# A different order for the first attention's prologue: one unit's row maxima ahead of the stream instead of two

**Profiler page.** One profiled execution on the slowest core, in us unless ns is written; L12 is line 12 of the kernel. 1 busy time (PEld: TensorE's weight loads), 2 busy tenths in 40 slices (PEclk: granted clock), 3 DMA queues, 4 the chain that ended last, 5 costly groups with the idle time before them and its releaser, 6 DMA issues.

```text
span 1243.1 us, 17983 instructions
## 1 busy us (share of the span) xinstructions
PE 1170.2 (94%) x6664; PEld 638.8 (51%) x6664; DVE 769.7 (62%) x1372; ACT 602.4 (48%) x874; POOL 622.5 (50%) x457
## 2 busy tenths in 40 slices
PE   5899999999999999999999968899999998999997
PEld 3454544445544445444455435466656653665564
DVE  6666666556656566655666537777867770456455
ACT  2245654545654445554455523385666666432121
POOL 1388887777988688967789931122222112000000
PEclk9799999999999999999999969999999999999999
DMA  6000000000000000000000000000000000000000
GB/s 194 1 2 1 2 1 2 1 1 2 1 1 1 2 1 1 1 1 2 1 2 1 1 0 1 1 2 1 1 2 1 2 1 1 1 1 9 9 1 17
DMA packets 9334, 8.33 MB, mean 7 GB/s; under 512 B 3104, under 2 KB 8736, under 8 KB 8992
## 3 DMA queue, kind: packets, MB, share of 16 engines
q1 hardware_dynamic: 9248, 7.19, 1.9%
HBM read 6.01 MB, written 1.05 MB: 6 GB/s over the span
## 4 chain that ended last, share of the span: by engine, by line
PE 84%; DVE 6%; issue 4%; ACT 2%; POOL 2%; DMA 0%; SPq 0%; ACTq 0%; DVEq 0%; POOLq 0%
PE SC L1311 19%; PE PV L1322 18%; PE MX L1285 6%; PE PV L1551 5%; PE SC L1577 5%; PE SC L1607 4%; PE SC L1608 4%; PE MX L1618 4%; PE MX L1405 3%; PE XP L1329 3%; PE XP L1268 3%; PE XP L1201 2%; DVE M L944 2%; POOL TS L423 2%; DVE MC L864 2%
## 5 line engine op out<-in xcount | busy, mean ns | idle before, releaser
L423 POOL TENSOR_TENSOR TS<-TS,P 128x1024 f32<-128x1024 f32 x192 | 456.9, 2379 | 84.8 <-ACT P L533 63.9
L864 DVE TENSOR_REDUCE MC<-MX 128x2 f32<-128x1024 f32 x246 | 301.3, 1225 | 168.1 <-PE MX L1285 166.5
L533 ACT ACTIVATE P<-SC 128x1024 f32<-128x1024 f32 x256 | 249.2, 1023 | 203.9 <-PE SC L1311 202.0
L1322 PE MATMUL PV<-P,V 128*64 128x512 f32 x1024 | 246.4, 602 | 0.0
L1311 PE MATMUL SC<-QHL,KK 64*128 64x512 f32 x1024 | 165.9, 402 | 0.0
L437 POOL TENSOR_SCALAR_AFFINE_SELECT P<-P 128x256 f32<-128x256 f32 x64 | 26.0, 407 | 214.0 <-ACT P L691 214.0
L1322 PEld LDWEIGHTS PV<-P,V 128*64 128x64 f32 x1024 | 64.9, 136 | 118.3 <-issue 90.4
L691 ACT ACTIVATE P<-SC 128x1024 f32<-128x1024 f32 (+1 forms) x96 | 88.4, 952 | 66.4 <-PE SC L1577 66.2
L1285 PE MATMUL MX<-KK,QHL 64*128 64x512 f32 x492 | 113.0, 454 | 4.5 <-DVE MC L864 3.5
L1311 PEld LDWEIGHTS SC<-QHL,KK 64*128 64x128 f32 x1024 | 94.8, 187 | 42.8 <-issue 25.0
L420 POOL TENSOR_TENSOR TS<-P 128x1024 f32<-128x1024 f32 x32 | 75.7, 2366 | 67.9 <-ACT P L533 67.9
(11 more groups left out here) (261 smaller groups left out, 1563.3 us busy)
## 6 DMA issues: line engine op xcount, KB each, us to landing
W13T<-in_L_ffn_w SPq DMA_DIRECT2D x1, 2048.0 KB, 7.9
X<-in_L_attn_x SPq DMA_DIRECT2D x2, 512.0 KB, 5.6
W2T<-in_L_ffn_w SPq DMA_DIRECT2D x1, 1024.0 KB, 9.7
MWB<-MR SPq DMA_DIRECT2D x64, 2.0 KB
out<-TS SPq DMA_DIRECT2D x4, 256.0 KB, 2.3
wqs<-in_L_attn_Wq SPq DMA_DIRECT2D x1, 512.0 KB, 4.2
wos<-in_L_attn_Wo SPq DMA_DIRECT2D x1, 512.0 KB, 5.6
AT<-in_L_wmod SPq DMA_DIRECT2D x1, 384.0 KB, 4.4
```

Source lines behind the costliest of these rows:

```text
L423: pool.tensor_tensor(TS[:, U % 2, :], TS[:, U % 2, :], buf1(kt), ALU.add).then_inc(s["sum"], 1)
L533: act.activation(buf1(kt), SCW[:, kt % 2, :], ACT.Exp, scale=DK ** -0.5).then_inc(s["exp"], 1)
L864: dve.tensor_reduce(MC[:, i % 2, :, i // 2], place(T, i), AX_X, ALU.max).then_inc(s["mred"], 1)
L1322: ins = mm(PV[64 * h:64 * h + 64, :], V1[b][:, kt, :], buf1(kt)[:, h * CH:(h + 1) * CH], start=(kt == 0), stop=(kt == NT - 1))
```

**Old kernel.**

| what | us |
|---|---|
| TensorE busy over the span | 1170.2 (94%) |
| VectorE, ScalarE, GpSimd busy | 769.7, 602.4, 622.5 |
| mean TensorE clock granted, whole span | 0.976 |
| 15 to 30 us: TensorE, VectorE busy | 11.66, 12.15 |
| 30 to 40 us: TensorE, VectorE busy | 7.65, 9.95 |
| 60 to 85 us: TensorE, VectorE busy | 25.00, 17.17 |
| VectorE starts the first normalisation | 13.42 |
| TensorE starts the first projection of keys | 16.79 |
| two maximum steps, in the chain of the running stream | 0.43 and 0.23 |
| small transfer (0.2 KB of key bias), issue to landing | 2.8 |

**Reference program.**

```python
mod = (silu(c) @ wmod).reshape(2, 6, 1, 128)      # sa, ca, ga, sb, cb, gb
ga, gb = [sign(g) * maximum(abs(g), 0.25) for g in (ga, gb)]
h = layernorm(x) * (1 + ca) + sa
q = (h @ Wq + bq).reshape(B, S, 16, 64); k = h @ Wk + bk; v = h @ Wv + bv
w = softmax(einsum('bshd,btd->bhst', q, k) / 8)
x = x + ga * (einsum('bhst,btd->bshd', w, v).reshape(B, S, 1024) @ Wo + bo)
h = layernorm(x) * (1 + cb) + sb
x = x + gb * ffn(h)     # second attention (16 heads of 8, causal) and 8 experts, top 2
```

**Patch.** Unit 1's maxima move from the prologue into the stream, and a new table, `maxima_at`, says which steps each unit's pass `k` does: two at a time in four passes of unit 0, two of unit 1, one of unit 2 and one of unit 3, one at a time elsewhere. Unit 0's steps alternate between `MX` and one buffer of `SC`. The modulation's matmuls signal in two groups, and the product of gate and output bias comes later. Keys and queries alternate, the values are computed into `PV` after the first two score blocks, and the low halves follow unit 0's maxima.

```diff
@@ -81,6 +81,20 @@
         STACK[J, 6] = (J + 2, 0)
     JOIN[J, 3] = (J + 1, 0)
     JOIN[J, 11] = (J + 1, 1)
+
+
+def maxima_at(U, k):
+
+
+    if U == 0:
+        return [(1, 2 * k), (1, 2 * k + 1)] if k < 4 else [(2, k - 4)]
+    if U == 1:
+        return [(2, 2 * k + 4), (2, 2 * k + 5)] if k < 2 else [(3, k - 2)]
+    if U == 2:
+        return [(4, k - 1)] if k else [(3, 6), (3, 7)]
+    if U == 3:
+        return [(5, k)] if k else [(4, 7), (5, 0)]
+    return [(U + 2, k)] if U + 2 < UNITS else []
 
 
 class Chain:
@@ -252,7 +266,7 @@
         SG = P[:, 0, 0:2, :]
         G = P[:, 1, :, :].rearrange("p (c f) q -> p c f q", c=NC)
 
-        names = """xld xld2 modld kvld qld old fld rawld idn tri io const vset csil cbc modp mod pone one
+        names = """xld xld2 modld kvld qld old fld rawld idn tri io const vset csil cbc modp modp2 mod pone one
             stat var ln0 root rstd xn hT hTc kp vp kk kl v1 q qhi qlo mx mred comb mt mrow mdma main exp pv pve sum
             den ln rd n0 n1 norm opa fa opb fb opT x1 xn2 h2 ss hn h3T h3c qkv rope qk
             ksz ks kT kTa kTd ktz kz1 qsj ta qta m2 m2red qsm tb qtb main2 exp2 tri2 pv2 ov ovt ao aoT aoTc
@@ -288,10 +302,7 @@
 
         def place(T, i):
 
-            n = T * MAXES + i
-            if n >= 2 * MAXES or n % 3 == 0:
-                return MX[:, :, :]
-            return SC[:, n % 3 - 1, :, :]
+            return SC[:, 0, :, :] if T == 0 and i % 2 else MX[:, :, :]
 
         def q_place(U):
             return PV[:, :] if U == 1 else XP[:, :]
@@ -488,6 +499,8 @@
 
             def out_a(part):
                 act.wait_ge(s["opa"], part + 1)
+                if part == 0:
+                    act.wait_ge(s["mod"], 3)
                 if part:
                     act.wait_ge(s["opT"], part)
                 b = part // 2
@@ -575,11 +588,12 @@
             for c in range(NC):
                 turned(0, c, SC[:, 0, c, :])
             act.wait_ge(s["kvld"], 16 * 6)
-            for c in range(NC):
-                keys(0, c, SC[:, 1, c, :])
             act.wait_ge(s["qld"], 32)
-            for U in range(3):
-                q_high(U)
+            keys(0, 0, SC[:, 1, 0, :])
+            q_high(0)
+            keys(0, 1, SC[:, 1, 1, :])
+            q_high(1)
+            q_high(2)
             act.wait_ge(s["fld"], 16 * 6)
             exps(0, 0)
             exps(0, 1)
@@ -784,9 +798,7 @@
                 link(dve.tensor_scalar(o, o, 0.25, None, ALU.max))
                 return dve.scalar_tensor_tensor(out=o, in0=sgn, scalar=1.0, in1=o, op0=ALU.subtract, op1=ALU.mult)
 
-            link(gate_mods(modc[:, 2, :], sgnc[:, :]))
-            dve.wait_ge(s["old"], 32)
-            tt(gabo[:, :], modc[:, 2, :], bos[:, 0:1].to_broadcast([128, B]), ALU.mult).then_inc(s["mod"], 1)
+            gate_mods(modc[:, 2, :], sgnc[:, :]).then_inc(s["mod"], 1)
             dve.wait_ge(s["rstd"], 1)
             for c in range(NC):
                 for t in range(HALF):
@@ -794,9 +806,13 @@
                     ins = dve.tensor_scalar(XN[:, c, t, :], X[:, 0, i, :], MV[:, i, 0:1], RS[:, i:i + 1],
                                             ALU.subtract, ALU.mult)
                 ins.then_inc(s["xn"], 1)
+            dve.wait_ge(s["modp2"], 1)
             for b, src in ((0, MX[:, 1, 0:384]), (1, PV[:, 0:384])):
                 ins = dve.tensor_copy(modr[:, b, :, :], src.rearrange("p (k d) -> p k d", k=3))
             ins.then_inc(s["mod"], 1)
+            dve.wait_ge(s["old"], 32)
+            dve.wait_ge(s["mod"], 1)
+            tt(gabo[:, :], modc[:, 2, :], bos[:, 0:1].to_broadcast([128, B]), ALU.mult).then_inc(s["mod"], 1)
             dve.wait_ge(s["mod"], 2)
             link(dve.tensor_scalar(modr[:, :, 1, :], modr[:, :, 1, :], 1.0, None, ALU.add))
             for b in range(B):
@@ -871,11 +887,11 @@
                 dve.tensor_reduce(MB[:, :], MC[:, :, :, :].rearrange("p k h t -> p (h t) k"), AX_X, ALU.max,
                                   negate=True).then_inc(s["comb"], 1)
 
-            def max_out(T):
+            def max_out(T, src):
                 dve.wait_ge(s["mt"], T + 1)
                 if T:
                     dve.wait_ge(s["mdma"], 32 * T)
-                dve.tensor_copy(MR[:, :], XP[0:MAXES, 0:128]).then_inc(s["mrow"], 1)
+                dve.tensor_copy(MR[:, :], src).then_inc(s["mrow"], 1)
 
             def newton_begin(U):
 
@@ -962,21 +978,16 @@
                 tt(AO[b][:, 4 * c:4 * c + 4, :].rearrange("p t (g j d) -> p j t g d", g=NG, j=HPG)[:, j],
                    x4[:, :, :, 0:HD], RC[:, :, :].unsqueeze(3).to_broadcast([128, 4, NG, HD]), ALU.mult).then_inc(s["ao"], 1)
 
-            for c in range(NC):
-                keys_low(0, c, SC[:, 1, c, :])
-            values(0, MX[:, 0, :])
-            q_low(0)
-            q_low(1)
             for i in range(MAXES):
                 max_of(0, i)
             max_join(0)
+            q_low(0)
+            max_out(0, MX[0:MAXES, 0, 0:128])
+            for c in range(NC):
+                keys_low(0, c, SC[:, 1, c, :])
+            q_low(1)
             q_low(2)
-            max_of(1, 0)
-            max_out(0)
-            for i in range(1, MAXES):
-                max_of(1, i)
-            max_join(1)
-            max_out(1)
+            values(0, PV[:, :])
             last = UNITS - 1
             for U in range(UNITS):
                 kind, n = FRONT.get(U, (None, 0))
@@ -993,10 +1004,12 @@
                 for k in range(STEPS):
                     if k == 4 and U:
                         newton_begin(U - 1)
-                    if U + 2 <= last:
-                        max_of(U + 2, k)
-                    if k == 1 and 0 < U < last:
-                        max_out(U + 1)
+                    for T, i in maxima_at(U, k):
+                        max_of(T, i)
+                        if i == MAXES - 1:
+                            max_join(T)
+                    if k == max(1, 5 - 2 * U) and U < last:
+                        max_out(U + 1, XP[0:MAXES, 0:128])
                     if k == 1 and U in (16, 24):
                         rotate(U // 4 - 3)
                     if k == 1 and U == last - 1:
@@ -1027,8 +1040,6 @@
                         normalize(U - 1)
                     if k == 6 and U + 3 <= last:
                         q_low(U + 3)
-                if U + 2 <= last:
-                    max_join(U + 2)
             dve.wait_ge(s["main"], UNITS * STEPS)
             for i in (3, 7):
                 dve.memset(QHL[:, i, :].bitcast(F32), 0.0).then_inc(s["ktz"], 1)
@@ -1170,11 +1181,12 @@
             pe.wait_ge(s["modld"], 32)
             pe.wait_ge(s["csil"], 1)
             for k in range(6):
-                mm(XP[:, k * B:(k + 1) * B], wmods[:, k * D:(k + 1) * D], csil[:, :], start=True, stop=True)
+                ins = mm(XP[:, k * B:(k + 1) * B], wmods[:, k * D:(k + 1) * D], csil[:, :], start=True, stop=True)
+            ins.then_inc(s["modp"], 1)
             pe.wait_ge(s["cbc"], 1)
             for b, o in ((0, MX[:, 1, 0:384]), (1, PV[:, 0:384])):
                 ins = mm(o, cbc[:, b, :], wmods[:, 3 * D:6 * D], start=True, stop=True)
-            ins.then_inc(s["modp"], 1)
+            ins.then_inc(s["modp2"], 1)
             pe.wait_ge(s["const"], 8)
             pe.wait_ge(s["vset"], 2)
 
@@ -1276,19 +1288,21 @@
                 if i == 0:
                     pe.wait_ge(s["qhi"], T + 1)
                     if T % PER == 0:
-                        pe.wait_ge(s["kk"], 2 * b + 2)
+                        pe.wait_ge(s["kk"], 2 * b + 2 if b else 1)
+                if T == 0 and i == 1:
+                    pe.wait_ge(s["kk"], 2)
                 n = T * MAXES + i
-                if n >= 3:
-                    pe.wait_ge(s["mred"], n - (2 if n < 2 * MAXES else 0))
+                if n >= 2:
+                    pe.wait_ge(s["mred"], n - (1 if T == 0 else 0))
                 for h in range(2):
                     own = slice(64 * h, 64 * h + 64)
                     ins = mm(o[:, h, :], QH[T % QBUFS][own, t * 128:(t + 1) * 128], KK[b][own, kc * CH:(kc + 1) * CH],
                              start=True, stop=True)
                 ins.then_inc(s["mx"], 1)
 
-            def max_turn(T):
+            def max_turn(T, o):
                 pe.wait_ge(s["comb"], T + 1)
-                pe.transpose(XP[0:MAXES, 0:128], MB[:, :], ident).then_inc(s["mt"], 1)
+                pe.transpose(o, MB[:, :], ident).then_inc(s["mt"], 1)
 
             def scores(U, kt):
 
@@ -1412,31 +1426,25 @@
                 pe.wait_ge(s["xn"], c + 1)
                 turn_rows(SC[:, 0, c, :], XN[:, c, :, :]).then_inc(s["hT"], 1)
             pe.wait_ge(s["kvld"], 16 * 6)
-            for c in range(NC):
-                keys(0, c, SC[:, 1, c, :])
             pe.wait_ge(s["qld"], 32)
+            keys(0, 0, SC[:, 1, 0, :])
             pe.wait_ge(s["mod"], 2)
             q_proj(0)
+            keys(0, 1, SC[:, 1, 1, :])
             q_proj(1)
```

(28 more changed lines are left out.)

**Predicted.** VectorE was taken as the limit in front of the stream, TensorE in it. Scores 14.2 us earlier against 18.5 us of costs gave about 4.3 us slower: 1249 us, range 1243.5 to 1256.

**Effect.** About level: a run takes 0.18% more time than it did.

The changed kernel took 1246.41 us (median of 22 runs, 1245.33 to 1248.84), the kernel before in the same comparison 1244.09 us (22 runs, 1242.48 to 1246.49). The ratio is 1.0018, 95% interval 1.0012 to 1.0024: 2.3 us slower. The median lies just inside the 0.2% line, and the interval reaches across it. The profiled execution of the changed kernel took 1246.15 us with a span of 1244.4 us, 1.3 us more than the span before.

What follows compares the result with a forecast made beforehand.

Steps and rivals of the forecast that it cites:

- a case that had been given 0.2: Whole kernel: time within 0.2% of the kernel before, chance 0.2; faster was given 0.15, slower 0.65.
- the mechanism: Scores start 14.2 us earlier, but moved maximum steps, values, row wait and transfers cost 18.5 us.
- four blocks: In the stream: one row-maximum step per four score and value blocks hides VectorE's reduction.
- the normalisation 2.0 us earlier: Prologue: VectorE no longer waits 3.01 us for late modulation matmuls, so normalisation starts about 2.0 us earlier.
- the first reduction at 18.9 us: Prologue: values, their addition and low halves leave its way, about 4.3 us more; 18.9 instead of 25.17 us.
- the first scores near 30.9: End of prologue: the 10.9 us after the reductions shrink to about 3; scores start 14.2 us earlier than 45.14.
- A pair: Stream: second step waits for the first's reduction, 1.23 us, plus handoffs and its own 0.33; 8 x 1.75 = 14 us.
- The values behind the first scores: After the first scores: values still take TensorE 1.75 us, more while the clock is at half; put at 2 us.
- The wait for the row in unit 1: Second unit: denominators wait for a transposed row just made, about 1.5 us.
- The two transfers of rows: First two rows' transfers leave little slack, 0.5 us each.
- pairs with gaps: First unit, slow side: they may keep the clock at half for more of the unit; no separate size given.

**Why the forecast of a small loss held, and where its size was off.**

The forecast was 1249 us, about 4.3 us slower, with a chance of 0.65 for a loss of more than 0.2%. Measured were 1246.4 us, 2.3 us slower, just inside 0.2%, a case that had been given 0.2. So the direction and the mechanism held, and the loss came out at about half the size.

**Main cause.** The change starts the stream 14.3 us earlier (first scores at 30.85 instead of 45.14 us) and pays more than that back in the first four units. Eight maximum steps had to catch up in the stream, each put directly behind another, and all steps there share one PSUM buffer. So TensorE, the engine that is always busy there, stood still for a whole VectorE reduction each time: step 0.45, handoff 0.02, reduction 1.24, handoff 0.04, second step 0.50 us, 2.25 us where one step had taken 0.43. In the kernel before each step stands behind two blocks of 1.84 to 1.87 us, longer than a reduction, and so the wait does not show (the forecast wrote four blocks; the chain has two). Eight pairs cost 14.8 us in the chain. With the reduction of each pair's first step cut to a quarter, which leaves out part of the maxima, and nothing else changed, the same stretch became 6.5 us shorter (88.54 instead of 95.01 us; 6.4 from the reductions' lengths), and the kernel 5.0 us faster than the changed one (3.2 to 6.7); TensorE's work was the same, so the wait is the cost. With the maxima of unit 1 and the values put back in front of the stream, the kernel was 3.2 us faster than the changed one (1.5 to 5.0).

**The gain was sized right.** The forecast had the normalisation 2.0 us earlier (measured 2.04), the first reduction at 18.9 us (18.72), and the first scores near 30.9 (30.85). That the scores came within 0.1 us is partly luck: two of the experiments keep this prologue as it is, and in their profiled executions the first projection of keys took 2.05 instead of 1.10 us and the scores started at 32.67 and 33.01 us. The split of the modulation alone, on the kernel before, made it 2.9 us faster: such time reaches the end.

**The costs, term by term.** A pair was put at 1.75 us more than a single step and measured 1.82, 14.8 in all. The values behind the first scores were put at 2 and took 1.95 us. The wait for the row in unit 1 was put at 1.5 and took 1.66 us. It has one more cause than foreseen: the statistics of the second batch and one more reduction stand on VectorE ahead of the copy. The two transfers of rows, put at 0.5 us each, cost nothing: the fourth term of the first scores ran without a gap in units 0 and 1. The first two score blocks gained 0.4 us, since the clock rose earlier in them. Together 14.8 + 1.95 + 1.66 - 0.4 = 18.0, less the 14.3 gained: 3.7 us, and the traces lie 3.85 us apart at the end of unit 3. The forecast said 4.3.

**Where the size was off.** The forecast took everything behind unit 3 as unchanged, and 2.3 us were measured at the end. In the two profiled executions, 1.6 us came back near 534 us, where the kernel before lost its clock behind a wait (one double block of scores in 3.13 us) and the changed kernel did not (1.84 us). Another 0.8 us went into the last units, where TensorE waits for GpSimd's sums in both kernels; from 690 to 705 us the kernel before had a granted clock of 0.89 and the changed kernel 1.00. So the term that was mis-sized is what happens behind unit 3: put at nothing, it gave back 2.4 us between the two traces. No run was made on either place, and why the clock fell there is open.

**The clock.** The forecast feared that pairs with gaps would hold the clock down. They did not: with TensorE busy 5.19 of 8 us in the pairs' stretch the granted clock was 1.00. The Trainium skill's page "TensorE: Matmul & The Clock Gate" (A second HAM failure mode: psum-queue depth-cycling) tells of a kernel whose clock swung because TensorE idled often between its groups of matmuls; the gaps of 1.3 us here did not do that. What does hurt is what follows a low stretch. With unit 1's maxima back in front but the values still behind the first scores, the clock stayed at half until 53.5 us, the values took 3.60 instead of 1.95 us, and a gain of 3.1 us at the first scores became a loss of 2.5 us at the first projection behind them. That kernel took 1247.5 us, no less than the changed one. So with unit 1's maxima alone put back the price of moving them does not show; with the values in front, too, it does.

**What stays open.** With the second step of each pair moved one block later the stretch became 2.6 us shorter, so that the wait is bound to the spacing, but the whole kernel became 2.6 us slower than the changed one. In its trace the later losses go with a lower granted clock (0.95 and 0.90 where the changed kernel has 1.00) in stretches that were not edited. All its eight executions had mean clocks of 0.978 or 0.981, where the changed kernel had 0.984 in 21 of 22; why the clock fell more often in it was not tried.

**What to carry to other kernels.**

Before work is moved out of a prologue into a saturated stream, count its buffers there: a step that costs only its own 0.2 to 0.4 us while the reduction hides behind two blocks costs the reduction's full length on top, 1.24 us here, when two steps follow each other on the same buffer. The Trainium skill's page "Perfetto Trace Analysis" (Optimization Strategy) reads the same gap, repeated on the engine that should be saturated, as a possible lack of room for the next tile; the trace agrees, with eight gaps of about 1.3 us behind one buffer. And set the same instruction of both traces side by side, unit by unit: here the lead went from 5.20 us to a lag of 3.85 within four units, which the end time alone does not show.

**What the runs showed of the hardware that was not expected.**

Executions of one kernel differ in their mean granted clock, and their times with it. Of the kernel before, twelve of 30 executions had a mean granted clock of 0.978 and a median of 1243.6 us, six had 0.974 and a median of 1247.3 us. In the first attention the seven traces, one of each kernel, show where such a loss falls: TensorE waits for normalised tokens near 360 and near 530 us in all of them. The three with unit 1's maxima back in front, with the values in front as well, or with the second steps one block later lost about 1.5 us behind the first wait (granted clock 0.95 from 350 to 385 us), the kernel before and the one with the shorter reductions behind the second (0.95 from 520 to 555 us), and the changed kernel and the one with the split alone behind neither (1.00 in both). Whether the kernel or the execution decides this is not shown. A difference of 2 us is better read in the stretch where the change acts.

In the kernel with the values behind the first scores, sixteen short matmuls stood where the stream's scores would have been, and half speed lasted until 53.5 us from a start at 42.08, though TensorE was busy all that time (12.00 us from 42 to 54); without them, in the kernel before, until about 49 from a start at 45.14. The Trainium skill's page "TensorE: Matmul & The Clock Gate" (What's actually happening) says that the number of matmuls that run at the low clock at the start of a kernel varies from run to run; the runs here do not separate that from the effect of the short matmuls.
